# Graph attention on one core: a reordered prologue and a reordered last stage

## What was changed

1. The LayerNorm factors: ScalarE gives half the standard deviation, one Heron step makes the standard deviation, and a reciprocal makes the factor (four small VectorE operations and one for the shift, instead of six). Group 0 needs no shift, VectorE normalises all four of its chunks, and its root stands before the norm of Wq^T Wk on ScalarE.
2. The scores of tiles 0 and 1 wait only for the high half of h; passes that need the half made last come last. For group 0 this is the low half of g, for the others the low half of h. Group 0's scores stand before the transposes of Wv. Later groups are transposed by halves of the features, each released by itself.
3. ScalarE scales Wv and copies the row of norms instead of VectorE. VectorE's program order in the prologue is new. The factors are made group by group up to group 5.
4. GpSimd starts each pair of biases, and each low half of v, only when the factors of a certain group are there.
5. In the first stage VectorE alternates between low halves of tile 0 and masks of tile 2.
6. TensorE does the scores of tile 31 right behind those of tile 30, ahead of the weighted sum of tile 29; ScalarE, VectorE and the DMA queue handle tile 31's probabilities first in their last stage.

```diff
-    BATCHES = [(g, g + 1) for g in range(4)] + [(g, g + 2) for g in range(4, XGROUPS, 2)]
-    BATCH_AT = {0: 2, 1: 3, 2: 4, 4: 5}
+    BATCHES = [(g, g + 1) for g in range(6)] + [(6, XGROUPS)]
+    BATCH_AT = {0: 2, 1: 3, 2: 4, 3: 5, 4: 6}
...
 sync, stage:
+                if is_last(i):
+                    turn_tile(i, r % 2)
                 if exists(i - 2):
                     store(i - 2)
                 if exists(i - 1):
                     load_residual(i - 1)
-                if exists(i):
+                if exists(i) and not is_last(i):
                     turn_tile(i, r % 2)
...
 gpsimd:
-            pool.wait_ge(rstd_ready, 2)
-            bias_of(0, 0)
-            bias_of(1, 0)
-            for g in range(LATE_V):
-                if g < PIECES - 1:
-                    bias_of(0, g + 1)
-                    bias_of(1, g + 1)
-                pool.wait_ge(v_read, g + 1)
-                chunks = slice(g * XG, (g + 1) * XG)
-                pool.tensor_tensor(vv[:, chunks, D:2 * D], v_f[g % 2], vv[:, chunks, 0:D], ALU.subtract
-                                   ).then_inc(v_ready, 1)
+            for g in range(PIECES):
+                pool.wait_ge(rstd_ready, g + 2)
+                if LATE_V and g > 1:
+                    split_v_lo(g - 2)
+                bias_of(0, g)
+                bias_of(1, g)
+            for g in range(2, LATE_V):
+                pool.wait_ge(rstd_ready, g + 4)
+                split_v_lo(g)
...
 scalar, prologue:
             def group_hT_hi(g):
-                act.wait_ge(xT_ready, g + 1)
-                for k in range(KC):
+                for k, turned_x in enumerate((xT_half_ready, xT_ready)):
+                    act.wait_ge(turned_x, g + 1)
                     hT_hi_of(g, k)
...
             split_first_g_hi(0)
+            act.wait_ge(inv_wv_ready, 1)
+            for k in range(KC):
+                last = act.activation(wv[:, k, :], wv[:, k, :], ACT.Copy, scale=inv_wv_norm[:, k:k + 1])
+            last.then_inc(wv_scaled, 1)
+            split_first_g_hi(1)
+            batch_std(1)
+            normalise(1)
+            batch_std(2)
             act.wait_ge(wvT_ready, 1)
             act.activation(wvT_hi[:, :, :].rearrange("p k d -> p (k d)"), wvT_ps[:, 0:KC * D],
                            ACT.Copy).then_inc(wvT_hi_ready, 1)
-            batch_std(1)
-            split_first_g_hi(1)
-            normalise(1)
+            act.wait_ge(norm_row_ready, 1)
+            act.activation(v_scale_row[:, :], norm_ps[:, 0:D], ACT.Copy).then_inc(v_scale_ready, 1)
...
 vector, batch_rstd:
-                step(dve.reciprocal(rstd0[:, cols], std[:, cols]))
-                step(dve.tensor_tensor(newton[:, cols], rstd0[:, cols], rstd0[:, cols], ALU.mult))
-                step(dve.scalar_tensor_tensor(newton[:, cols], mean_var[:, cols, 1], LN_EPS, newton[:, cols],
+                step(dve.reciprocal(inv_half_std[:, cols], half_std[:, cols]))
+                step(dve.scalar_tensor_tensor(quotient[:, cols], mean_var[:, cols, 1], LN_EPS, inv_half_std[:, cols],
                                               ALU.add, ALU.mult))
-                step(dve.tensor_scalar(newton[:, cols], newton[:, cols], -0.5, 1.5, ALU.mult, ALU.add))
-                step(dve.tensor_tensor(rstd[:, cols], newton[:, cols], rstd0[:, cols], ALU.mult))
-                dve.scalar_tensor_tensor(shift_x[:, cols], mean_var[:, cols, 0], -1.0, rstd[:, cols],
-                                         ALU.mult, ALU.mult).then_inc(rstd_ready, 1)
+                step(dve.scalar_tensor_tensor(std[:, cols], quotient[:, cols], 0.25, half_std[:, cols],
+                                              ALU.mult, ALU.add))
+                last = dve.reciprocal(rstd[:, cols], std[:, cols])
+                if n:
+                    step(last)
+                    last = dve.scalar_tensor_tensor(shift_x[:, cols], mean_var[:, cols, 0], -1.0, rstd[:, cols],
+                                                    ALU.mult, ALU.mult)
+                last.then_inc(rstd_ready, 1)
...
 vector, stage:
+                if is_last(i):
+                    for j in range(PIECES):
+                        mask(i, par, j)
+                    bias_for_exp(i, par, PIECES - 1)
+                    invert_sums(i - 1, 1 - par)
                     for g in range(PIECES):
-                        split_p_lo(TILES - 1, 1 - par, g, last_lo_ready)
+                        split_p_lo(i, par, g, last_lo_ready)
+                    finish(i - 2, par)
+                    return
...
                 if is_tile(i, EARLY):
-                    split_p_lo(0, 0, 0, first_lo_ready)
-                    split_p_lo(0, 0, 1, first_lo_ready)
-                    split_late_v_lo(XGROUPS - 1)
-                    mask(i, par, 0)
-                    for j in range(2):
-                        mask(i, par, 1 + j)
-                        split_p_lo(0, 0, 2 + j, first_lo_ready)
-                    mask(i, par, 3)
+                    for j in range(PIECES):
+                        split_p_lo(0, 0, j, first_lo_ready)
+                        if j == 1:
+                            split_late_v_lo(XGROUPS - 1)
+                        mask(i, par, j)
...
 vector, prologue:
             half_hT_lo(0, hT_half_ready)
             half_hT_lo(1, hT_ready)
+            chunk_stats(1)
             dve.wait_ge(wv_norm_ready, 1)
-            step(dve.reciprocal(inv_wv_norm[:, :], wv_norm[:, :]))
-            for k in range(KC):
-                last = dve.tensor_scalar(wv[:, k, :], wv[:, k, :], inv_wv_norm[:, k:k + 1], None, ALU.mult)
-            last.then_inc(wv_scaled, 1)
+            dve.reciprocal(inv_wv_norm[:, :], wv_norm[:, :]).then_inc(inv_wv_ready, 1)
             split_first_g_lo(0)
-            group_stats(1)
+            mean_and_var(1)
+            dve.tensor_scalar(neg_a_norm[:, :], a_norm[:, :], -1.0, None, ALU.mult).then_inc(neg_a_ready, 1)
             batch_rstd(1)
+            group_stats(2)
+            mask_early(0, 0)
...
+            batch_rstd(2)
+            group_hT_lo(1)
             split_first_g_lo(1)
-            group_stats(2)
-
-            for g in range(XGROUPS):
+            mask_early(0, 1)
+            group_stats(3)
+
+            for g in range(1, XGROUPS):
...
-                for h in {0: (3, 4), 1: (5,), 2: (6,), 3: (7,)}.get(g, ()):
+                for h in {1: (4,), 2: (5,), 3: (6, 7)}.get(g, ()):
                     group_stats(h)
...
 tensor:
+            def turn_x(g):
+
+                pe.wait_ge(hT_ready, g)
+                pe.wait_ge(xn_ready, g * XG)
+                for k in range(KC):
+                    for c in range(XG):
+                        last = pe.transpose(xT_ps[:, k, c * P:(c + 1) * P],
+                                            x_in[:, g * XG + c, k * P:(k + 1) * P], ident[:, :])
+                    last.then_inc(xT_half_ready if k == 0 else xT_ready, 1)
...
+            def early_scores(g, i, first, late, late_ready):
+
+                passes = [(q, h, k) for q, h in first + late for k in range(KC)]
+                for n, (q, h, k) in enumerate(passes):
+                    if n == KC * len(first):
+                        pe.wait_ge(late_ready, g + 1)
+                    last = pe.matmul(score_ps[g % 2][:, i * BANK:(i + 1) * BANK], q[:, k, i * P:(i + 1) * P],
+                                     h[:, k, g * BANK:(g + 1) * BANK], start=(n == 0), stop=(n == len(passes) - 1))
+                last.then_inc(scores_ready, 1)
...
-                if exists(i):
+                if exists(i) and not is_last(i):
                     scores(i, r)
-                    if r == GT - 1 and not is_last(i):
+                    if r == GT - 1:
                         pe.wait_ge(g_ready, n + 2)
                         project_g(n + 1)
+                if is_tile(i, TILES - 2):
+                    scores(i + 1, r + 1)
...
             project_first_g(0)
-            turn_wv()
             pe.wait_ge(hT_ready, 1)
             project_first_g(1)
+
+            pe.wait_ge(g_hi_ready, 1)
+            for i in range(EARLY):
+                early_scores(0, i, [(gT_hi, hT_hi), (gT_hi, hT_lo)], [(gT_lo, hT_hi)], g_ready)
+            turn_wv()
             spread_norms()
-
-            for g in range(XGROUPS):
-                pe.wait_ge(hT_ready, g + 1)
-                if g == 0:
-                    pe.wait_ge(g_ready, 1)
+            turn_x(1)
+            pe.wait_ge(v_scale_ready, 1)
+            pe.wait_ge(wv_ready, 1)
+            project_v(0)
+            for g in range(1, XGROUPS):
+                pe.wait_ge(hT_hi_ready, KC * (g + 1))
                 if g == 1:
                     pe.wait_ge(g_ready, 2)
                 wait_reuse(pe, scores_masked, EARLY * (g - 1))
                 for i in range(EARLY):
-                    scores_of_bank(score_ps[g % 2][:, i * BANK:(i + 1) * BANK], i, g * BANK).then_inc(scores_ready, 1)
```

(89 more changed lines are left out.)

## The computation

```python
def reference(x, adj, Wq, Wk, Wv):             # x 4096x256 f32, adj 4096x4096 bool
    m, v = mean(x, -1), var(x, -1)
    h = maximum((x - m) / sqrt(v + 1e-5), 0)
    q, k, v = h @ Wq.T, h @ Wk.T, h @ Wv.T
    mask = adj.T
    scores = where(mask, q @ k.T, -1e30)
    attn = where(mask, softmax(scores, axis=1), 0)
    return x + attn @ v
```

## Where the time went without the edit

| | before |
|---|---|
| time, median of three runs | 744.91 us (742.88 to 745.3) |
| profiled execution | 745.34 us |
| its span | 743.5 us |
| TensorE matmul busy | 727.1 us, 98% |
| ScalarE busy | 472.9 us, 64% |
| VectorE busy | 286.5 us, 39% |
| GpSimd busy | 283.7 us, 38% |
| mean granted TensorE clock | 0.998 of full speed |

### Profiler output for the unedited kernel

The page is one execution under the profiler, slowest core; times in us unless marked ns, Lnnn a source line. Parts: engine busy times, 40 slices in busy tenths (PEclk is TensorE's granted clock), DMA queues, the critical chain, the costliest instruction groups (busy, mean ns, idle before and its releaser), DMA issues.

```text
span 743.5 us, 12422 instructions
## 1 busy us (share of the span) xinstructions
PE 727.1 (98%) x4038; PEld 399.5 (54%) x4038; DVE 286.5 (39%) x650; ACT 472.9 (64%) x618; POOL 283.7 (38%) x152
## 2 busy tenths in 40 slices
PE   8789999999999999999999999999999999999997
PEld 7456455555555554555555554555555555555556
DVE  4976614333223334333233333323243333223343
ACT  3665957566776666577765666776665667756642
POOL 1443462234444333344442333444422344443320
PEclk9999999999999999999999999999999999999999
DMA  7220878568764666676664667656665777666656
GB/s 256 70 65 1 140 166 157 128 149 157 142 129 111 137 134 138 141 153 124 139 130 107 138 141 155 141 118 137 135 133 114 154 155 147 112 118 139 107 114 123
DMA packets 289241, 97.61 MB, mean 131 GB/s; under 512 B 272064, under 2 KB 285120, under 8 KB 289216
## 3 DMA queue, kind: packets, MB, share of 16 engines
q1 hardware_dynamic: 288944, 97.03, 62.3%
q10 hardware_dynamic: 272, 0.26, 0.1%
HBM read 25.95 MB, written 4.19 MB: 41 GB/s over the span
## 4 chain that ended last, share of the span: by engine, by line
PE 86%; SPq 1%; DMA 1%; issue 0%; DVE 0%; ACT 0%; DVEq 0%
PE score_ps L862 41%; PE acc_ps L901 28%; PE acc_ps L902 14%; PE g_ps L855 2%; DMA pT<-p_lo 1%; SPq L307 1%; SPq L312 1%; ACT p_hi L485 0%; PE acc_ps L898 0%; PE acc_ps L899 0%; DVE attn_scaled L695 0%; DVE y L700 0%; ACT score L478 0%; DVE exp_bias L653 0%; SPq L223 0%
## 5 line engine op out<-in xcount | busy, mean ns | idle before, releaser
L377 POOL TENSOR_TENSOR p_lo<-score,p_hi 128x1024 f16<-128x1024 f32 x120 | 256.6, 2140 | 378.5 <-ACT p_hi L485 377.8
L901 PE MATMUL acc_ps<-vv,pT 128*128 128x512 f16 x992 | 324.0, 379 | 0.0
L478 ACT ACTIVATE score<-score,exp_bias,a_norm 128x1024 f32<-128x1024 f32 x128 | 157.4, 1230 | 198.9 <-DVE exp_bias L653 196.6
L902 PE MATMUL acc_ps<-vv,pT 128*128 128x256 f16 x1024 | 279.1, 273 | 0.0
L862 PE MATMUL score_ps<-hT_hi,gT_hi 128*128 128x512 f16 x512 | 152.8, 380 | 8.0 <-DVE hT_lo L602 6.7
L901 PEld LDWEIGHTS acc_ps<-vv,pT 128*128 128x128 f16 x992 | 97.1, 98 | 117.0
L627 DVE CUSTOM_DVE_ANT_0 score<-score_ps,edge_bias 128x1024 f32<-128x1024 f32 (+1 forms) x32 | 38.0, 1190 | 310.3 <-PE score_ps L862 173.5
L862 PE MATMUL score_ps<-hT_lo,gT_hi 128*128 128x512 f16 x512 | 153.1, 381 | 0.0
L862 PE MATMUL score_ps<-hT_hi,gT_lo 128*128 128x512 f16 x512 | 152.8, 380 | 0.0
L627 DVE CUSTOM_DVE_ANT_0 score<-score_ps,edge_bias,row_max 128x1024 f32<-128x1024 f32 (+1 forms) x104 | 125.8, 1211 | 62.6 <-PE score_ps L862 50.6
L485 ACT ACTIVATE p_hi<-score 128x1024 f16<-128x1024 f32 x128 | 135.3, 1057 | 10.7 <-ACT score L478 8.2
(11 more groups left out here) (97 smaller groups left out, 322.0 us busy)
## 6 DMA issues: line engine op xcount, KB each, us to landing
edges<-in_adjT SPq DMA_DIRECT2D x32, 512.0 KB, 3.7
x_res<-in_x SPq DMA_DIRECT2D x32, 128.0 KB, 2.4
out<-y SPq DMA_DIRECT2D x32, 128.0 KB, 2.3
pT<-in_x SPq DMA_DIRECT2D x7, 512.0 KB, 6.9
pT<-p_hi SPq DMA_TRANSPOSE x128, 3.3
pT<-p_lo SPq DMA_TRANSPOSE x128, 3.3
pT<-in_x SPq DMA_DIRECT2D x2, 256.0 KB, 4.4
p_hi<-in_Wk ACTq DMA_DIRECT2D x1, 256.0 KB, 3.9
```

Source lines behind the costliest of these rows:

```text
L377: pool.tensor_tensor(piece(p_lo, g), piece(score(i, par), g), piece(p_hi, g), ALU.subtract).then_inc(lo_ready, 1)
L478: act.activation(piece(score(i, par), g), piece(score(i, par), g), ACT.Exp, bias=exp_bias[:, par:par + 1], scale=a_norm[:, 0:1], accum_out ...
L901: pe.matmul(acc(par), pT[:, par, 0, c, :], vv[:, c, :], start=(c == 0), stop=False)
L902: last = pe.matmul(acc(par)[:, 0:D], pT[:, par, 1, c, :], vv[:, c, 0:D], start=False, stop=(c == CHUNKS - 1))
```

## Measured

Run time went down by 1.4%.

The changed kernel takes 734.25 us (733.67 to 734.44, four runs), the kernel before 745.11 us (742.88 to 745.57, four runs): a ratio of 0.9855 with a 95% interval of 0.9844 to 0.9867, or 10.9 us less. The forecast was 736.9 us, so 2.7 us more went than was forecast; the result lies 0.35 us above the lower end of the forecast range.

A forecast was written before the change was run, and what follows sets the result against it. TensorE was taken to bound the kernel, busy 727.1 of 743.5 us. Terms 1.1 + 5.1 + 1.3 + 1.0 - 0.8 = 7.7 us, plus a small part of the clock's cost, led to 736.9 us, range 733.9 to 740.3.

The forecast's parts named there:

- From group 2 on the low-half passes stand last: Prologue: with low-half scores last and x transposed one k at a time, ScalarE's and VectorE's parts fit under 6.2 us.
- VectorE is loaded 5.6 us per group: Prologue, from group 2 on: VectorE's load is about 5.6 us per group, 7.4 where two groups' statistics meet.
- The three other waits on the low half are worth 5.1 us: Prologue scores: the other three TensorE waits on hT_lo, 5.1 us, mostly go.
- 0.8 us is given back where two groups' statistics meet: Prologue: VectorE's load reaches 7.4 us where two groups' statistics meet, so 0.8 us is given back.
- Group 1's scores start 1.1 us sooner: Prologue: group 1's scores, at 26.67 before, start near 25.6, after the second projection's low half: 1.1 us.
- Nothing is won ahead of the first projection: Kernel start: the ten filler products end near 11.7 us regardless of VectorE, so the first projection stays at 13.8.
- The mask ahead of the second low split wins 1.3: First stage: masking tile 2's first piece ahead of the second low split removes 1.3 us.
- the last tile's early scores 1.0: Ending: the last two tiles' scores together give softmax and transposes ten more microseconds, removing the 1.0 us wait.
- The low clock between 44 and 48 us: Prologue: slow score products cost about 1.9 us after a gap that would go; only a small part counted.
- With fewer gaps the clock could fall more often: Strongest opposing case: ten low-clock stretches cost 19 us less 8 gained, ending near 756 us; slower given 0.02.

The follow-up runs named there:

- both variants that kept two gaps: The kernel before with only high halves first in the scores (743.48 us), and with only the two late parts (742.20 us).
- the two late parts alone: The kernel before with only VectorE's alternation of low halves and masks, and tile 31's early scores and probabilities: 742.20 us, ratio 0.9953.

## Afterwards

### Why the prediction was right in time and wrong in its reason

The forecast was 736.9 us with a range of 733.9 to 740.3, and 734.25 was measured, just inside the lower end. It named the places where TensorE waited, and all of them went. The main cause of the measured outcome is a different one from the one it gave: **GpSimd no longer holds up VectorE's small operations.** GpSimd's waits for the factors alone, put into the kernel before, won 6.9 us, where the whole change won 10.9; taken out of the changed kernel they cost 4.1. The two sizes differ because the rest of the change removes part of the same waits and also keeps the clock up.

- *From group 2 on the low-half passes stand last, and the transposes are released by halves, so the low half of h no longer holds TensorE.* This reason doesn't carry the gain. The pass order alone in the kernel before won 1.6 us. With it taken out of the changed kernel two of four runs took 733.7 and 734.0 us, as fast as with it; the other two took 737.1 and 737.3 with a granted clock of 0.998 and 0.997, so it stays open whether the order helps to keep the clock up. In the changed kernel the low half is simply on time: done at 30.67 us for scores that start at 31.02. The release of the transposes by halves was not measured alone; with everything but GpSimd's waits changed, TensorE still idled 2.5 us on the low half. That the 5.1 us of this step came true is luck as far as this reason goes: it was the whole idle time there, taken off for a reason that by itself is worth a fraction of it.
- *VectorE is loaded 5.6 us per group.* It came out near that: 5.3 us of work in the 6.08 us from the chain at 28.50 us to the next at 34.58. But a load of this size leaves room for small operations of 0.16 us only. In the kernel before VectorE worked 7.0 of the 7.56 us from 31.27 to 38.83, since it had 0.90 and 0.99 us among the small ones. The next chain had 1.10, 0.97 and 0.99. Each of these ended 0.02 to 0.04 us behind a GpSimd operation. The diff said that GpSimd waits for the factors, and the prediction gave that no term. It is the term that carries the sum: the held operations lost 1.56 and 2.55 us ahead of groups 2 and 3, and with GpSimd's waits alone 1.56 and 2.49 us were won there.
- *The three other waits on the low half are worth 5.1 us.* The size was 5.67 by the starts of the groups (2.50, 2.51, 0.66), since each wait costs 0.16 us more than its idle time.
- *0.8 us is given back where two groups' statistics meet.* 0.45 us was: group 5's values of v wait 0.28 us for a low half of v on VectorE. But VectorE wasn't late by its own load there. It had been idle for 2.06 us, waiting for ScalarE's copy of the values, and ScalarE had first waited 0.74 us for the double statistics and then had a table load of 1.28 us; no run separates the two.
- *Group 1's scores start 1.1 us sooner.* They start 1.73 us sooner, at 24.94 us. The forecast had them wait for the low half of the second projection, near 25.6. That half was done at 24.79, and TensorE, still busy with the values of v, went on without a wait. With GpSimd's waits alone this start came no sooner, so it belongs to the other edits of the prologue.
- *Nothing is won ahead of the first projection.* Right: 14.00 against 13.79 us, behind the filler products and what follows them.
- *The mask ahead of the second low split wins 1.3, the last tile's early scores 1.0.* Right: 1.27 and 1.13 us by the starts, and 2.5 us when both parts were measured alone.
- *The low clock between 44 and 48 us cost about 1.9 us and only a small part comes back.* Mis-sized: all of it came back, 1.69 us between the starts of groups 3 and 4. It fell in the kernel before and in both variants that kept two gaps of 2.2 to 2.3 us ahead of it, to 0.81 over 43 to 52 us; with GpSimd's waits alone, where the first of the two had become 0.77 us and the second none, it was 1.00. That the gaps cause the fall is borne out by these four traces; that it is all there is to it isn't, since one run of the two late parts alone, a kernel whose trace has the gaps, kept its clock (740.18 us at 1.0), and two runs of the changed kernel with the old pass order, which waits 0.5 us once in its trace, lost some.
- *With fewer gaps the clock could fall more often.* It did not; the changed kernel ran at 1.0 in all four runs.

In the sum: 1.73 + 5.67 + 1.69 - 0.45 + 1.27 + 1.13 = 11.04 us between the two traces, where 7.7 was forecast. (The forecast of 736.9 us also counted 0.3 for the clock.) The missing 3.3 us are the clock (1.69), the start of group 1 (0.6), the waits' hidden part (0.6) and the smaller give-back (0.35), with 0.1 at the end.

The Trainium skill has the rule for the main cause. Its page "SBUF — State Buffer", in "Who interferes with whom", states that a VectorE instruction with two SBUF inputs contends with a GpSimd instruction that reads SBUF, that one in a 2-port mode contends with GpSimd too, and that whichever issues first has the shared port pair for its whole instruction while the other blocks. The traces here agree for two inputs: such operations on four numbers took up to 1.79 us beside GpSimd, while a reciprocal with one SBUF input kept its 0.17 and the mask, with one input in PSUM, its 0.75. The one-input tensor_scalar took 0.99 us beside GpSimd; by that rule it would have to be in a 2-port mode, and no trace here shows the mode.

### What to carry to other kernels

Look in the trace for tiny VectorE operations whose duration is several times that of their twins and which end with a GpSimd operation; if they stand in a chain that others wait for, order GpSimd behind the chain by a semaphore, even though its inputs are ready sooner. GpSimd's waits for the factors, with no work removed, were worth 6.9 us here. When a diff has a new wait on an engine that isn't the bottleneck, ask which operation it keeps clear, and give it a term. And count a TensorE stall from start to start of the same product, in both kernels, so that the lost overlap and the clock are in it (a wait of 2.33 us of idle time cost 2.50 here, and the clock's fall 1.69). A wait that goes isn't proof of the reason that was given for it: change that one thing alone, in both kernels.

### What the runs showed of the hardware

A VectorE operation on 128x4 numbers took 1.79 us, eleven times its 0.16, held by one GpSimd operation of 2.12 us. Being held isn't fair sharing: it ended with the GpSimd operation, within 0.04 us each time in the chains read here. And the clock's fall is not a fixed property of a kernel: the kernel before with the two late parts alone had 740.18 us with a granted clock of 1.0 and 742.06 to 742.41 with 0.997.
